# Four feed-forward steps placed in the memory steps, and a feed-forward that rounds in PSUM

## What was changed

Of the 16 steps of the feed-forward's first part, the first four are issued by every engine right after the last four steps of the memory attention (`start`, called after each step t of the second attention), and the first part's pipelines begin at step 4. The normalization of x for the feed-forward is no longer written out: ScalarE makes mean - x, GpSimd takes the root-mean-square from the variance, and the reciprocal standard deviation cancels in the quantization. The bias of the first weight is put into PSUM for columns 0 to 511 only; VectorE scales columns 512 to 1023 and adds their bias in one instruction, and ScalarE applies silu to the result in place. VectorE takes mean and variance of tile 0 at the start of the second part. In the second part the quantized tile is no longer written by VectorE: TensorE multiplies each block of the normalized tile by a diagonal with the row scales, which transposes and scales it, and adds 1.5 x 2^23 by a one-row bf16 matmul, so that PSUM rounds. Where two ScalarE instructions read PSUM there is one over 1024 columns, and PE and ACT run the second part unrolled instead of in a loop. Cut to its core:

```diff
+                if k == 0:
+                    pool.wait_ge(f.stats, f.base + t + 1)
+                    wait(pool, s["eps"], n - 1)
+                    pool.tensor_tensor(ms[u], f.var[u], c_1eps, ALU.mult).then_inc(s["squares"], 1)
                 pool.wait_ge(s["squares"], n + 1)
...
-            def act_squares(act, t, u):
-                act.wait_ge(f.xn, f.base + t + 1)
-                wait(act, s["eps"], t - 1)
-                wait(act, s["squares"], t)
-                act.activation(xn_all[:, 3072:3072 + D], slot2(xn, u, D), ACT.Square, scale=D ** -0.5,
-                               accum_out=ms[u]).then_inc(s["squares"], 1)
+            def ffn_stats(dve, t, u):
+                wait(dve, f.xn, f.base + t - 1)
+                wait(dve, s["squares"], t - 1)
+                front_stats(dve, f, t, u)
+            def act_apart(act, t, u):
+                act.wait_ge(f.stats, f.base + t + 1)
+                wait(act, s["rounded"], t - 1)
+                wait(act, s["abs"], t - 1)
+                act.activation(slot2(xn, u, D), tile_of(x, t), ACT.Identity, bias=f.mean[u], scale=-1.0
+                               ).then_inc(f.xn, 1)
             def act_first(act, t, u, i):
-                if there(t + 1):
-                    act_squares(act, t + 1, 1 - u)
                 if there(t - 2):
                     act.wait_ge(s["h_ps"], 2 * (t - 1))
-                    act.wait_ge(s["factor"], 3 * (t - 1))
+                    act.wait_ge(s["unscale"], t - 1)
                     wait(act, s["silu"], 2 * (t - 2))
                     act.copy(tick_act, c_eps)
-                    for j in range(2):
-                        act.activation(H[:, ds((t - 2) * INNER + j * 512, 512)], HB[u][j],
-                                       ACT.Silu, scale=unscale[u]).then_inc(s["silu"], 1)
+                    act.activation(H[:, ds((t - 2) * INNER, 512)], HB[u][0],
+                                   ACT.Silu, scale=unscale[u]).then_inc(s["silu"], 1)
                 if there(t):
                     act.wait_ge(s["qT_ps"], t + 1)
                     wait(act, s["h_ps"], 2 * (t - 1))
+                    if there(t + 2):
+                        act.wait_ge(f.stats, f.base + t + 3)
+                        act.wait_ge(s["rounded"], t + 1)
+                        act.wait_ge(s["abs"], t + 1)
                     act.activation(qT[u][:, 0:D], TB[u][:, 0:D], ACT.Identity, bias=c_nmagic
                                    ).then_inc(s["qT"], 1)
+                if there(t + 2):
+                    act.activation(slot2(xn, u, D), tile_of(x, t + 2), ACT.Identity, bias=f.mean[u],
+                                   scale=-1.0).then_inc(f.xn, 1)
+                if there(t - 2):
+                    upper = H[:, ds((t - 2) * INNER + 512, 512)]
+                    act.wait_ge(s["h_bias"], t - 1)
+                    act.activation(upper, upper, ACT.Silu).then_inc(s["silu"], 1)
             def pe_first(pe, t, u, i):
                 if there(t):
                     pe.wait_ge(s["diag"], t)
                     wait(pe, s["silu"], 2 * (t - 2))
-                    for j in range(2):
-                        pe.matmul(HB[1 - u][j], diag[1 - u], b1[:, j * 512:(j + 1) * 512],
-                                  start=True, stop=False)
+                    pe.matmul(HB[1 - u][0], diag[1 - u], b1[:, 0:512], start=True, stop=False)
                     pe.wait_ge(s["qT"], t)
                     for j in range(2):
                         for c in range(KT):
                             mm = pe.matmul(HB[1 - u][j], qT[1 - u][:, c * P:(c + 1) * P],
-                                           wq[0][:, c, j * 512:(j + 1) * 512], start=False,
-                                           stop=(c == KT - 1))
+                                           wq[0][:, c, j * 512:(j + 1) * 512],
+                                           start=(j == 1 and c == 0), stop=(c == KT - 1))
                         mm.then_inc(s["h_ps"], 1)
...
             def dve_first(dve, t, u, i):
                 if there(t):
                     dve_largest(dve, t, u, 0)
+                    dve_inverse(dve, t, u, 0)
                 if there(t + 2):
-                    front_stats(dve, f, t + 2, u)
-                if there(t):
-                    dve_inverse(dve, t, u, 0)
-                if there(t + 1):
-                    front_xn(dve, f, t + 1, 1 - u, [(s["squares"], t), (s["rounded"], t), (s["abs"], t)])
-                    dve_abs(dve, t + 1, 1 - u)
-                if there(t):
-                    dve.wait_ge(s["factor"], 3 * t + 2)
+                    ffn_stats(dve, t + 2, u)
+                if there(t):
+                    dve.wait_ge(s["factor"], 2 * t + 1)
                     wait(dve, s["qT_ps"], t - 1)
                     dve.tensor_scalar(q32[u][:, 0:D], slot2(xn, u, D), factor[u], MAGIC, ALU.mult,
                                       ALU.add).then_inc(s["rounded"], 1)
+                    dve.wait_ge(s["factor"], 2 * t + 2)
                     wait(dve, s["h_ps"], 2 * (t - 1))
                     dve.tensor_scalar(diag[u], ident, inv_unscale[u], None, ALU.mult
                                       ).then_inc(s["diag"], 1)
+                if there(t + 1):
+                    dve_abs(dve, t + 1, 1 - u)
+                if there(t - 2):
+                    dve.wait_ge(s["h_ps"], 2 * (t - 1))
+                    dve.wait_ge(s["unscale"], t - 1)
+                    dve.scalar_tensor_tensor(H[:, ds((t - 2) * INNER + 512, 512)], HB[u][1], unscale[u],
+                                             b1[:, 512:1024], ALU.mult, ALU.add
+                                             ).then_inc(s["h_bias"], 1)
             def pool_first(pool, t, u, i):
                 if there(t):
-                    pool_factors(pool, t, u, 0)
-                if there(t + 2):
-                    front_rstd(pool, f, t + 2, u)
+                    pool_factors(pool, t, u)
                 if there(t + 1):
                     pool_rms(pool, t + 1, 1 - u, 0)
-                if there(t):
-                    pool_unscale(pool, t, u, 0, (s["silu"], 2 * (t - 1)))
+                if there(t - 1):
+                    pool_unscale(pool, t - 1, 1 - u, 0, (s["silu"], 2 * (t - 2)))
+                if there(t):
                     pool.wait_ge(f.xn, f.base + t + 1)
                     pool.tensor_tensor(tile_of(x, t), tile_of(x, t), row_bias[:, 2 * D:3 * D],
                                        ALU.add).then_inc(s["x_bias"], 1)
...
-            def act_int(act, t, u, half):
-                act.activation(qT[u][:, half * 512:(half + 1) * 512], TB2[u][half], ACT.Identity,
-                               bias=c_nmagic).then_inc(s["qT"], 1)
+            def act_int(act, t, u):
+                act.activation(qT[u], TB2[u], ACT.Identity, bias=c_nmagic).then_inc(s["qT"], 1)
...
-                    pe.wait_ge(s["rounded"], NB + t)
-                    wait(pe, s["qT"], NB + 2 * (t - 2))
+                    y = H[:, (t - 1) * INNER:t * INNER]
+                    pe.wait_ge(s["ln"], t)
+                    pe.wait_ge(s["diag"], NB + t)
+                    wait(pe, s["qT"], NB + t - 2)
                     for c in range(8):
-                        mm = pe.transpose(TB2[1 - u][c // 4][:, c % 4 * P:(c % 4 + 1) * P],
-                                          q32[1 - u][:, c * P:(c + 1) * P], ident)
+                        pe.matmul(TB2[1 - u][:, c * P:(c + 1) * P], y[:, c * P:(c + 1) * P],
+                                  diag[1 - u], start=(c % 4 == 0), stop=False, skip_group_check=True)
+                    for k in range(2):
+                        mm = pe.matmul(TB2[1 - u][:, k * 512:(k + 1) * 512], ones_bf[0:1, :], magic[0:1, :],
+                                       start=False, stop=True, skip_group_check=True)
                     mm.then_inc(s["qT_ps"], 1)
+            def dve_moments(dve):
+                dve.wait_ge(s["gelu"], 1)
+                dve.wait_ge(f.xn, f.base + NB)
+                dve.wait_ge(s["squares"], NB)
+                for k in range(2):
+                    dve.bn_stats(f.bn_buf[:, 6 * k:6 * k + 6], H[:, k * 512:(k + 1) * 512]).then_inc(f.bn_done, 1)
+                dve.wait_ge(f.bn_done, f.base + NB + 2)
+                dve.bn_aggr(f.mv_buf[:, 0:2], f.bn_buf).then_inc(s["mean"], 2)
+                dve.wait_ge(s["mean"], 2)
+                dve.engine_nop().then_inc(s["var"], 1)
             def dve_second(dve, t, u, i):
                 if there(t):
...
+                    dve.wait_ge(s["inverse"], NB + t)
+                    dve.wait_ge(s["rms127"], NB + t)
+                    wait(dve, s["qT_ps"], NB + t - 2)
+                    dve.tensor_scalar(diag[1 - u], ident, inverse[1 - u], rms127[1 - u], ALU.mult, ALU.mult
+                                      ).then_inc(s["diag"], 1)
...
-                if there(t - 1):
-                    dve.wait_ge(s["factor"], made(1, t - 1) + 1)
```

(82 more changed lines are left out.)

57 lines of the change are left out of this document (28 added, 29 removed).

## The program it belongs to

```python
def rms_norm(x):
    return x * rsqrt(mean(x * x, -1) + 1e-5)
def act_quant(x):                      # rounds to 255 levels per row
    scale = 127.0 / clip(max(abs(x), -1), 1e-5)
    return clip(round(x * scale), -128, 127) / scale
def weight_quant(w):                   # to -1, 0, 1 times one scale
    scale = 1.0 / clip(mean(abs(w)), 1e-5)
    return clip(round(w * scale), -1, 1) / scale
def bitlinear158(x, w, b):
    return act_quant(rms_norm(x)) @ weight_quant(w).T + b
# w1: 1024 x 256, w2: 256 x 1024
x = x + bitlinear158(layer_norm(gelu(silu(bitlinear158(layernorm(x), w1, b1))), ln_g, ln_b), w2, b2)
```

## The kernel as it stood

| what | value |
|---|---|
| time, median of 3 runs | 766.74 us (761.93 to 771.69) |
| the profiled execution: its own time, its span | 765.48 us, 763.6 us |
| TensorE (PE) busy, share of span | 634.6 us, 83% |
| VectorE (DVE) busy | 544.2 us, 71% |
| ScalarE (ACT) busy | 385.6 us, 50% |
| GpSimd (POOL) busy | 329.3 us, 43% |
| mean granted TensorE clock | 0.911 |

### Its profile

How to read it: one execution, slowest core, us unless ns; L and a number is a source line. 1 busy time by engine, 2 the same in 40 slices (tenths; PEclk the granted TensorE clock), 3 DMA queues, 4 the chain that set the end, 5 groups by cost and what they waited for, 6 DMA issues and landing times. The chain is left out here.

```text
span 763.6 us, 15646 instructions
## 1 busy us (share of the span) xinstructions
PE 634.6 (83%) x4418; PEld 453.0 (59%) x4419; DVE 544.2 (71%) x1180; ACT 385.6 (50%) x829; POOL 329.3 (43%) x642
## 2 busy tenths in 40 slices
PE   4999999969999799798998678999997489715665
PEld 3788888854444375476776567877786333314444
DVE  4789888856999865333223788999995556379995
ACT  2677777750000033143331456777775256679993
POOL 1223222254767333611113453333332478468883
PEclk9999999999999879989999889999998599956666
DMA  8904100001322000274531130000000000000011
GB/s 302 412 7 134 57 0 0 1 1 27 53 46 52 14 1 20 105 228 132 158 103 55 41 126 2 3 1 0 0 1 1 0 1 0 0 1 0 5 50 55
DMA packets 27337, 41.93 MB, mean 55 GB/s; under 512 B 3520, under 2 KB 22608, under 8 KB 26400
## 3 DMA queue, kind: packets, MB, share of 16 engines
q1 hardware_dynamic: 23808, 31.14, 13.4%
q0 software_dynamic: 3488, 10.28, 3.8%
HBM read 31.15 MB, written 10.26 MB: 54 GB/s over the span
## 5 line engine op out<-in xcount | busy, mean ns | idle before, releaser
L216 POOL TENSOR_TENSOR var_eps<-mv,powers 128x1 f32<-128x1 f32 x96 | 19.8, 206 | 229.5 <-DVE mv L211 229.2
L450 ACT COPY wide<-ps 128x512 f32<-128x512 f32 x128 | 75.2, 587 | 37.6 <-PE ps L307 37.2
L523 DVE TENSOR_REDUCE work<-ps 128x8 f32<-128x1024 f32 x64 | 78.0, 1219 | 15.0 <-PE ps L299 14.9
L676 PE MATMUL ps<-ctxT,small 128*128 128x512 f32 x192 | 83.7, 595 | 1.1 <-ACT xnT_all L652 0.8
L307 PE MATMUL ps<-ident,work 128*128 128x128 f32 x512 | 80.1, 279 | 3.5 <-ACT wide L450 3.5
L526 DVE TENSOR_TENSOR work<-ps,work 128x1024 f32<-128x1024 f32 x64 | 78.4, 1225 | 5.3 <-DVE work L523 0.2
L445 ACT ACTIVATE work<-work 128x1024 f32<-128x1024 f32 x64 | 67.8, 1059 | 15.1 <-DVE work L526 14.6
L715 POOL TENSOR_TENSOR ctxT<-xn_all 128x1024 f32 (+1 forms) x32 | 60.0, 1895 | 24.1 <-PE ps L676 24.1
L307 PEld LDWEIGHTS ps<-ident,work 128*128 128x128 f32 x512 | 59.0, 142 | 15.8 <-issue 11.3
L676 PEld LDWEIGHTS ps<-ctxT,small 128*128 128x128 f32 x192 | 36.2, 191 | 46.6 <-issue 43.3
L219 POOL TENSOR_TENSOR rstd<-var_eps,powers 128x1 f32<-128x1 f32 x96 | 55.3, 576 | 7.5
(11 more groups left out here) (190 smaller groups left out, 1531.4 us busy)
## 6 DMA issues: line engine op xcount, KB each, us to landing
wide<-in_expert_gu SPq DMA_DIRECT2D x1, 4096.0 KB, 21.3
small<-hank SPq DMA_DIRECT2D x32, 128.0 KB, 3.7
sorted_x<-small POOLq DMA_DIRECT2D x1, 2944.0 KB, 11.9
work<-sorted_x SPq DMA_DIRECT2D x23, 128.0 KB, 2.1
sorted_y<-work POOLq DMA_DIRECT2D x23, 128.0 KB, 2.4
xn_all<-in_ctx_rev_t SPq DMA_DIRECT2D x1, 2048.0 KB, 10.9
wide<-in_expert_d SPq DMA_DIRECT2D x1, 2048.0 KB, 25.6
xn_all<-in_ffn_w SPq DMA_DIRECT2D x2, 1024.0 KB, 6.9
```

The source lines that it names most:

```text
L450: act.copy(probT[r], T).then_inc(s["pT"], 1)
L523: dve.tensor_reduce(m, S2[g], AX.X, ALU.max).then_inc(s["mx"], 1)
L676: mm = pe.matmul(ps[4 * u + o], toep[u][:, c, lt * P:(lt + 1) * P], kv[u][:, c, half * 512:(half + 1) * 512], start=(c == 1 - lt), stop=(c ...
```

## Forecast, written ahead of the run

The prediction took TensorE to bound the feed-forward's first part and VectorE its second. Gains of 6 (weave), 6 (first part), 2 (changeover) and 6.5 us (second part), together 20.5 us, gave 746 us, between 735 and 758.

## On the chip

The kernel now needs 2.9% less time.

The changed kernel takes 744.31 us (median, 741.79 to 744.95) against 765.75 us (761.93 to 771.69) for the kernel before, timed beside it: a ratio of 0.9707, 95% interval 0.964 to 0.9775. The profiled execution took 744.95 us with a span of 743.3 us.

A forecast was written before the change was run, and what follows sets the result against it.

The forecast's parts named there:

- the weave: End of the memory attention: four steps woven into the idle memory tail hide up to 13 us; 6 us counted.
- the changeover: Between first and second part: with tile 0's moments on VectorE, one ScalarE pass and GpSimd hops leave: about 2 us.
- the step that failed: First part: TensorE binds at 3.2 us a tile; half the bias matmuls leave, VectorE limits at 2.7; 6 us gained.
- its first reason: Second part, VectorE-bound: it loses the 752 ns rounding pass, gains a 283 ns diagonal; 0.47 us x 14 tiles, 6.5 us.
- the rival that did not come: First part: TensorE at half clock, some 5.5 us a tile, eats the weave, ends at 768 us; within 2%: 0.25.

## Afterwards

### Why the sum was right and three of its terms were not

The change was forecast at 746 us, 20.5 us less than before, from four terms. The time was 744.31 us, a gain of 20.5 us between the two profiled executions as well and of 21.4 between the medians. The main cause of the gain is the first part of the feed-forward: it ended 14.9 us earlier after the last attention tile (59.05 against 73.98 us). The largest piece, 6 to 8 of the 14.9 us, is what stays when the four steps placed in the memory steps (the weave) and the bias on VectorE are both undone (66.20 us): it belongs to the rewritten normalization, with the new order of the steps, for which the forecast had no term of its own. The second part gave 5.4 us. That the sum agreed is partly luck: the first part's work gave 6 us more than forecast, and the weave, the changeover and the second part together 6 us less.

**What bounds the first part: the step that failed.** The forecast read TensorE's 18.22 of 20 us at full clock as the bound. With half of the bias matmuls gone VectorE was to become the limit at 2.7 us a tile instead of 3.2: 0.5 us over 12 tiles, 6 us. The step did fall from 3.31 to 2.74 us. But with all bias matmuls put back and no step woven it was 2.93 us, TensorE having the same matmuls per tile as before: 0.38 of the 0.57 us were not the bias. The 3.31 us were set by GpSimd's stream, which the forecast had only as the next limit (16.00 of 20 us busy): from 630 to 650 us the chain of work that ends last runs 10.2 us through GpSimd's instructions, 1.1 us through VectorE's and none through TensorE's, and VectorE waited up to 1.1 us in each step for GpSimd's power. The rewrite takes the normalizing pass and its power, 0.68 us a tile on GpSimd, out of the stream; no run puts the old normalization back alone, so its share and that of the new order are not separated. Some 3 to 4 us of the gain come before the fifth tile, outside the 12 steps that the forecast counted. Only with the rewrite in place does TensorE bind, at 19.57 of 20 us with all bias on it, and only then does the bias on VectorE bring its 4.5 us (5.9 in the woven kernel, where all bias on TensorE costs 9.4 us of the whole time, 753.69 us). So the first part without the weave gave 12.3 us (73.98 to 61.73) and not 6. What sets the new 2.74 us was not tested. The Trainium skill says in "Trainium Kernel Development and Optimization", section "Performance Expectations", that matmul busy time "is a bad metric for how close a kernel is to roofline, because matmuls are pipelined". These traces agree: a TensorE busy for 91% of the stretch hid a step that fell by 0.38 us with no matmul removed.

**The weave: right in direction, too large.** Forecast 6 us; with no step woven the first part was 2.7 us longer. The first feed-forward matmuls came 7.5 us earlier, but memory's last update moved from 604.66 to 611.06 us, and the first four tiles needed 4.9 us more beside it, at a granted clock of 0.50 from 600 to 610 us. The whole kernel without the weave took 749.32 us, 5 us more, of which 2.6 us was a round at half clock in the second part of the profiled execution. Kernels with all bias on TensorE had such a round with the weave and without, so whether the 2.6 us are the weave's is open.

**The changeover: 2 us forecast, none found.** Giving tile 0's moments to VectorE takes one ScalarE pass off the front of the chain, but the next link, GpSimd's mean of tile 1, queues behind GpSimd's power for tile 0, and without VectorE's moments the changeover is as long (17.92 and 17.90 us). With tile 1's mean ahead of that power, in a kernel with TensorE's order changed, it fell from 18.25 to 16.52 us. The error was to price an instruction taken off a chain without asking for what the next one waits.

**The second part: right for its first reason, and then something else binds.** The forecast was 6.5 us, from 0.47 us a tile less on a full VectorE; measured were 5.4 us from the first to the last copy off PSUM. With the rounding pass back on VectorE the step was 5.17 us and the second part 8.5 us longer, at 754.14 us. But the new step of 4.57 us is no longer VectorE's: half of its maximum left out changed nothing (68.60 against 68.61 us), and half of ScalarE's sum of squares left out changed nothing either (68.60 us). It is a round trip, copy off PSUM 1.12, second-weight matmuls 1.05, diagonals 1.79 and one-row matmuls 0.55 us, in which TensorE and ScalarE wait for each other; with the one-row matmuls left out the second part fell to 67.13 us (743.30 us in all, within the scatter of the changed kernel). ScalarE's own 4.49 us and VectorE's 4.62 us lie so close that breaking one of the three yields little.

**The clock: the rival that did not come.** The strongest way to no gain was a TensorE granted half clock for lack of work. In the first part it stayed at 1.00 though busy only 15.53 of 20 us, and in the second it rose from 0.67 to 1.00, with TensorE busy 15.17 us in 20 after against 12.39. Busy time alone does not tell the clock: without the one-row matmuls TensorE was busy 12.26 us in 20 and was granted 1.00. In the kernel before, the rise would have been worth little: with idle-time matmuls added to it, fourteen of its sixteen tiles' second-weight matmuls ran at full clock instead of eight, and it took 762.55 against 763.86 us, ratio 0.9976 (0.9952 to 1.0001). Yet without the rise the new round trip would be longer: in one round at half clock, in the kernel with no step woven, the copies came 7.17 us apart instead of 4.58, and the diagonals took 3.62 us where they take 1.95 us otherwise (both as the timeline has them, with the pipeline's end).

### What to carry to other kernels

An engine that is 91% busy need not be the limit: follow the chain of work back through a few steady steps, look in the list of waits for the one wait that recurs in every step, and price its removal before you price the busiest engine's instructions. Where three limits lie within 0.15 us of each other, as in the second part, relief of one shows almost nothing in the time. When four terms are summed, check each afterwards by cutting both traces at the same events, since a sum can be right with terms that are not. An order change on one engine moves waits to others: exchanging two blocks on TensorE to break a 4.57 us trip made one of 8.5 us through VectorE.

### What the runs showed of the hardware that was not expected

A matmul in float32 of a 128x128 block with a diagonal costs twice a transpose of the same block: eight diagonals took 1.79 us at full clock (sixteen records), while eight transposes of the kernel before took 0.89 us, as its chain shows near the end at full clock:

```profile
757.19 0.89 PE ps L1621 x8
```

The forecast had counted the transposes as unchanged and only the one-row matmuls as added; this second cost, 0.9 us of the trip's 4.57, is what put the round trip of TensorE and ScalarE level with VectorE.

GpSimd's power of one 128x1 column took 0.55 us in some places and 1.40 us in others of the same kernel: at 655.95 us in the changed kernel, beside VectorE's centring of 1024 columns, it took 1.40 us, and at 664.73, beside VectorE's maximum, 0.55 us. The Trainium skill states in "SBUF — State Buffer", section "SBUF: two separate sides", that VectorE and GpSimd share a port pair that one of them holds for a whole instruction while the other is blocked, among the cases an operation of VectorE with two SBUF inputs against one of GpSimd that reads SBUF. The rows fit: the centring reads two tensors from SBUF and ends at 656.95 us, 0.40 us before the power does, and the maximum reads one.

With four woven steps TensorE was granted 0.50 from 600 to 610 us although it was busy for 7.00 of 10 us (half clock, 1.2 GHz); from 610 to 620 us, with 8.35 of 10 us busy, it was granted 0.96.
